# A fused two-layer kernel: the routed experts of layer 1 as sorted 128-row blocks inside attention 1

### What is the reference?

```python
xn = layernorm(x)                                  # 2048 x 128
q, k, v = lowrank(xn, Uq, Vq, bq), ...             # 8 heads of 16
s = softmax(q @ k.T / 4) @ v                       # no mask, 2048 x 2048 a head
scores = softmax(xn @ gate_w.T)                    # 8 experts
w = scores * top2_mask(scores)                     # two of eight experts a row
h = silu(g) * u                                    # g, u: 176 columns each, for every expert
out = sum_e w[:, e] * (h[e] @ down[e].T)
shared = silu(xn @ sg.T) * (xn @ su.T) @ sd.T      # width 352
f = out + sigmoid(xn @ shared_gate.T) * shared
x = x + s * silu(f)
```

### What does the change do?

The expert stage keeps only the eight items of the shared expert. Beside them run 80 maxima (ten an item): those of unit 0 and the first 16 of unit 1. The ranks and slots of layer 1's routed rows are computed there as well; the rows are scattered to their slots in DRAM by 32 indirect DMAs, and 39 blocks of 128 rows are computed inside attention 1, seven a unit, one for every two key blocks. A block has a transpose, four up products (88 columns each), two down products, all in PSUM bank 7 one after the other. Its Silu is built from an exponential (ScalarE), an addition and a reciprocal (DVE) and two products (GpSimd). Its weights come by seven DMAs. The maxima in attention 1 run 1.25 units ahead, in banks 5 and 6; the values add up in bank 4 in every unit. The blocks' results are gathered by 32 indirect DMAs, and the silu of the sum is built on ScalarE and DVE beside the last unit. Loops are unrolled. The diff, cut to its core:

```diff
+        def max_bank(p):
+            return 5 + p % 2
...
+        def max_product(pe, p):
+            if p >= N_MAX:
+                return
+            u, hd, t, kc = max_item(p)
...
+            if p >= 2:
+                pe.wait_ge(MX.mxr, p - 1)
+            PE_.matmul(ps[:, max_bank(p), :], q1s[0:KS1, h0 + hd, q0 + P * t:q0 + P * (t + 1)],
+                       k1s[0:KS1, h0 + hd, kc * GT:(kc + 1) * GT], start=True, stop=True).then_inc(MX.mx, 1)
...
@@ -1313,6 +1327,163 @@
...
+        def b1_rows(pe, i):
+            if i >= NB0:
+                return
+            if i:
+                pe.wait_ge(MG.ex, i)
+            pe.wait_ge(MC.x[i % 4], 16 * (i // 4 + 1))
+            PE_.transpose(ps[:, 7, 0:P], xs[:, i % 4, :], ident[:, :]).then_inc(MC.xT, 1)
+        def b1_up(pe, i):
+            pe.wait_ge(MC.xTc, i + 1)
+            pe.wait_ge(w1[i % 2], 32 + 16 * 7 * (i // 2 + 1))
+            if i:
+                pe.wait_ge(MC.yc, i)
+            for c in range(4):
+                last = PE_.matmul(ps[0:E88, 7, c * P:(c + 1) * P], wup[:, i % 2, c * E88:(c + 1) * E88],
+                                  xsT[:, i % 2, :], start=True, stop=True, skip_group_check=True)
+            last.then_inc(MC.up, 1)
+        def b1_down(pe, i):
+            pe.wait_ge(MC.hid, i + 1)
+            pe.wait_ge(MC.xTc, min(i + 2, NB0))
+            for c in range(2):
+                last = PE_.matmul(ps[:, 7, 0:P], h_at(i)[:, c * P:(c + 1) * P], wdn[0:E88, i % 2, c, :],
+                                  start=(c == 0), stop=(c == 1), skip_group_check=True)
+            last.then_inc(MC.dn, 1)
+        def b1_rows_copy(act, i):
+            if i >= NB0:
+                return
+            act.wait_ge(MC.xT, i + 1)
+            if i >= 2:
+                act.wait_ge(MC.up, i - 1)
+            S_.activation(xsT[:, i % 2, :], ps[:, 7, 0:P], ACT.Copy).then_inc(MC.xTc, 1)
+        def b1_gates(act, i):
+            act.wait_ge(MC.up, i + 1)
+            if i >= 2:
+                act.wait_ge(MC.hid, i - 1)
+            S_.activation(gu_at(i), ps[0:E88, 7, :], ACT.Copy).then_inc(MG.guc, 1)
+            S_.activation(ex_at(i), ps[0:E88, 7, 0:2 * P], ACT.Exp, scale=-1.0).then_inc(MG.ex, 1)
+        def b1_y(act, i):
+            act.wait_ge(MC.dn, i + 1)
+            if i >= 4:
+                act.wait_ge(MC.ys[i % 4], 16 * (i // 4))
+            S_.activation(ys[:, i % 4, :], ps[:, 7, 0:P], ACT.Copy).then_inc(MC.yc, 1)
+        def b1_sigmoid(dve, i):
+            ex = ex_at(i)
+            dve.wait_ge(MG.ex, i + 1)
+            V.tensor_scalar(ex, ex, 1.0, None, ALU.add).then_inc(MG.den, 1)
+            dve.wait_ge(MG.den, 2 * i + 1)
+            V.reciprocal(ex, ex).then_inc(MG.den, 1)
+        def b1_pool(pool, i):
+            gu, ex, h = gu_at(i), ex_at(i), h_at(i)
+            pool.wait_ge(MG.guc, i + 1)
+            if i >= 2:
+                pool.wait_ge(MC.dn, i - 1)
+            G_.tensor_tensor(h, gu[:, 0:2 * P], gu[:, 2 * P:4 * P], ALU.mult).then_inc(MG.gu, 1)
+            pool.wait_ge(MG.gu, i + 1)
+            pool.wait_ge(MG.den, 2 * i + 2)
+            G_.tensor_tensor(h, h, ex, ALU.mult).then_inc(MC.hid, 1)
...
+                return
+            if i < 2:
+                sp.wait_ge(M1.dn, 2 * NG)
+            else:
+                sp.wait_ge(MC.dn, i - 1)
+            e = sp.value_load(eblk[0:1, i:i + 1], min_val=0, max_val=E0 - 1)
+            up = A.up1[ds(e, 1)].rearrange("o d f -> (o d) f")
+            for to, at, w in ((0, 0, P), (P, 2 * P, IR1), (I1, P, P), (I1 + P, 2 * P + UP_AT, IR1)):
...
@@ -1490,44 +1671,45 @@
...
+                for kb in range(NKB):
...
+                    att1_exp(act, n, kb % 2, late, 0)
+                    if kb % 2 == 0:
+                        if kb == 0 and u:
+                            b1_rows_copy(act, PER1 * u)
+                        elif kb == 2 and u == 0:
+                            b1_rows_copy(act, 0)
+                        elif kb >= 4:
+                            b1_rows_copy(act, PER1 * u + kb // 2 - 1)
...
+                    else:
+                        i = PER1 * u + kb // 2 - 2
+                        if kb >= 5 and i < NB0:
+                            b1_y(act, i)
+                    att1_exp(act, n, kb % 2, late, 1)
+                    if kb == 0 and u:
...
+                    if kb % 2 and kb >= 3 and PER1 * u + kb // 2 - 1 < NB0:
+                        b1_gates(act, PER1 * u + kb // 2 - 1)
...
@@ -1570,90 +1753,80 @@
...
+            SHARED_MAX = (64 + AHEAD) // (2 * NG)
+            pe.wait_ge(w1[0], 32)
+            for k in range(2 * NG):
+                e, g = k // NG, k % NG
+                if k == 1:
+                    pe_rank(pe, R1, MC)
+                if k == NG:
+                    pe.wait_ge(w1[1], 32)
+                if k == 0:
+                    pe.wait_ge(s_stk1, 2 * len(PRODUCTS1) * 16 * NG)
...
+                at = [SHARED_MAX * k]
+                def beside():
+                    if at[0] < SHARED_MAX * (k + 1):
+                        max_product(pe, at[0])
+                        at[0] += 1
+                up1(pe, k, g, e, k == 0, beside)
+                if k:
+                    down1(pe, k - 1, (k - 1) % 2, (k - 1) // NG, k <= 2, beside)
+                while at[0] < SHARED_MAX * (k + 1):
+                    beside()
+            down1(pe, 2 * NG - 1, 1, 1, False)
...
+                for kb in range(NKB):
+                    n = NKB * u + kb
+                    p0 = 64 * (u + 1) + AHEAD + NG * kb
+                    last = n + 1 == NKB * NU1
+                    if kb == NKB - 1 and not last:
+                        pe.wait_ge(MX.row, ROW * (u + 2))
+                    if not last:
+                        att1_score(pe, n + 1, (n + 1) // NKB, (n + 1) % NKB, 0)
+                    max_product(pe, p0)
...
+                    if not last:
+                        att1_score(pe, n + 1, (n + 1) // NKB, (n + 1) % NKB, 1)
...
+                    max_product(pe, p0 + 1)
+                    if kb == 0:
+                        if u:
+                            pe.wait_ge(AB.oT, u)
+                        att1_clear(pe, 4)
+                    i = PER1 * u + kb // 2 - 1
+                    if kb % 2 == 0 and (i - 1 < NB0 if kb >= 4 else kb == 0 and 0 < PER1 * u <= NB0):
+                        b1_down(pe, i - 1 if kb else i)
+                    if kb == 1 and u:
+                        pe.wait_ge(MC.yc, min(PER1 * u, NB0))
...
+                    att1_pv(pe, n, kb % 2, 4, 0)
+                    att1_pv(pe, n, kb % 2, 4, 1)
+                    max_product(pe, p0 + 2)
+                    max_product(pe, p0 + 3)
+                    if kb % 2 == 0 and kb >= 2 and i < NB0:
+                        if kb == 2 and u:
+                            pe.wait_ge(AB.o, u)
+                        b1_up(pe, i)
+                    if kb % 2 and (kb > 1 or u == 0):
+                        b1_rows(pe, i + 1)
...
@@ -1678,60 +1852,49 @@
...
+            for k in range(2 * NG):
+                for p in range(10 * k, 10 * k + 6):
+                    max_reduce(dve, p)
...
+                mult1(dve, k, k % 2, k >= 2)
+                if 1 <= k <= 3:
+                    dve_slots(dve, R1, MC, R1_STEPS, 2 * k - 2)
+                    dve_slots(dve, R1, MC, R1_STEPS, 2 * k - 1)
+                for p in range(10 * k + 6, 10 * k + 10):
+                    max_reduce(dve, p)
+                if k:
+                    moe_add(dve, M1, k - 1, 4 - (k - 1) % 2, (k - 1) % NG, gate1, k > 1)
+            moe_add(dve, M1, 2 * NG - 1, 3, NG - 1, gate1, True)
...
+                for kb in range(NKB):
+                    p0 = 64 * (u + 1) + AHEAD + NG * kb
+                    max_reduce(dve, p0)
+                    max_reduce(dve, p0 + 1)
+                    i = PER1 * u + kb // 2 - 2 if kb >= 4 else PER1 * u - 1
+                    if kb % 2 == 0 and kb != 2 and 0 <= i < NB0:
+                        b1_sigmoid(dve, i)
+                    max_reduce(dve, p0 + 2)
+                    max_reduce(dve, p0 + 3)
...
+            dve.wait_ge(MC.gat, 16 * 2 * NT)
+            for g in range(NG):
+                dve_gathered1(dve, g)
+            for g in range(NG):
+                dve_gate(dve, g)
+                if g < NG - 1:
+                    dve_result(dve, g)
             finish(NU1 - 1)
+            dve_result(dve, NG - 1)
```

More of the change, by code:

```diff
@@ L196, in __init__ @@
         self.add = sem(prefix + "_add")
+class GatedSems:
+    def __init__(self, sem, prefix):
+        self.guc = sem(prefix + "_guc")
+        self.ex = sem(prefix + "_ex")
+        self.gu = sem(prefix + "_gu")
+        self.den = sem(prefix + "_den")
+        self.nex = sem(prefix + "_nex")
+        self.fin = sem(prefix + "_fin")
 class RouteSems:
@@ L313, in build @@
         M0, M1 = MoeSems(sem, "m0"), MoeSems(sem, "m1")
-        MB = BlockSems(sem, "mb")
+        MB, MC = BlockSems(sem, "mb"), BlockSems(sem, "mc")
```

(223 more changed lines are left out.)

153 lines of the change are left out of this document (63 added, 90 removed).

### What did one profiled run look like?

One profiled execution on the slowest core, in us unless ns is written; L12 is line 12 of the kernel. 1 busy time (PEld: TensorE's weight loads), 2 busy tenths in 40 slices (PEclk: granted clock), 3 DMA queues, 4 the chain that ended last, 5 costly groups with the idle time before them and its releaser, 6 DMA issues.

```text
span 1342.5 us, 22146 instructions
## 1 busy us (share of the span) xinstructions
PE 1126.8 (84%) x7871; PEld 542.7 (40%) x7871; DVE 745.8 (56%) x1518; ACT 807.7 (60%) x1021; POOL 88.7 (7%) x77
## 2 busy tenths in 40 slices
PE   4767898888887767698446899999899999999998
PEld 3542242122216767565334465555422222222221
DVE  4555523121112333368754578989678888888701
ACT  5566859999994555466344322222356666666797
POOL 1000005400000000044500000000000000000000
PEclk9887979999999888858766899999899999999999
DMA  6000000200005554410029700000000000000000
GB/s 176 1 0 1 1 1 32 70 1 1 1 0 171 153 160 140 127 32 26 8 44 141 108 11 19 10 20 10 1 1 0 1 1 1 1 1 1 2 16 16
DMA packets 47946, 50.65 MB, mean 38 GB/s; under 512 B 6224, under 2 KB 35312, under 8 KB 47856
## 3 DMA queue, kind: packets, MB, share of 16 engines
q1 hardware_dynamic: 45808, 45.24, 13.7%
q0 software_dynamic: 2048, 4.20, 1.0%
HBM read 37.95 MB, written 11.40 MB: 37 GB/s over the span
## 4 chain that ended last, share of the span: by engine, by line
PE 62%; ACT 14%; DVE 12%; issue 10%; DMA 2%; SPq 1%; DVEq 0%; ACTq 0%
PE ps L1244 9%; PE ps L1311 8%; PE ps L1294 7%; PE ps L678 7%; ACT sb_ring L1805 6%; PE ps L887 5%; DVE sb_mxp L1253 4%; PE ps L653 4%; PE ps L1187 3%; PE ps L1064 2%; PE ps L789 2%; DVE sb_acc L904 2%; PE ps L1073 2%; PE ps L1381 1%; DMA sb_xs<-xs_dram 1%
## 5 line engine op out<-in xcount | busy, mean ns | idle before, releaser
L1253 DVE TENSOR_REDUCE sb_mxp<-ps 128x512 f32 (+1 forms) x512 | 326.3, 685 | 71.6 <-PE ps L1244 70.3
L1303 ACT ACTIVATE sb_ring<-ps 128x1024 f32<-128x1024 f32 x256 | 249.3, 1021 | 107.4 <-PE ps L1294 106.5
L1805 ACT ACTIVATE sb_ring<-ps 128x1024 f32<-128x1024 f32 (+1 forms) x288 | 258.1, 976 | 35.6 <-PE ps L653 35.5
L1244 PE MATMUL ps<-sb_stack 96*128 96x512 bf16 (+1 forms) x512 | 183.1, 385 | 8.8 <-DVE sb_mxp L1253 4.8
L1294 PE MATMUL ps<-sb_stack 98*128 98x512 bf16 x512 | 152.6, 384 | 10.9 <-DVE sb_mxp L1253 6.0
L678 PE MATMUL ps<-sb_ring,sb_v_all 128*32 128x512 f32 (+3 forms) x1280 | 153.6, 562 | 7.4 <-DVE sb_ring L665 6.9
L665 DVE TENSOR_TENSOR sb_ring<-sb_ring,sb_tri 128x256 f32<-128x256 f32 (+1 forms) x96 | 49.2, 514 | 194.8 <-ACT sb_ring L1805 194.0
L1311 PE MATMUL ps<-sb_ring,sb_v_all 128*32 128x512 f32 x1024 | 137.3, 607 | 0.0
L653 PE MATMUL ps<-sb_stack 32*128 32x512 f16 (+3 forms) x640 | 100.4, 365 | 34.1 <-ACT sb_ring L1805 27.8
L1187 PE MATMUL ps<-sb_xnT_all,sb_wup 128*128 128x512 f32 (+1 forms) x240 | 124.3, 611 | 5.5 <-ACT sb_pT L1353 2.9
L1244 PEld LDWEIGHTS ps<-sb_stack 96*128 96x128 bf16 (+1 forms) x512 | 44.5, 96 | 174.9 <-DVE sb_mxp L1253 131.4
(11 more groups left out here) (209 smaller groups left out, 1267.1 us busy)
## 6 DMA issues: line engine op xcount, KB each, us to landing
sb_stack<-parts_dram SPq DMA_DIRECT2D x48, 128.0 KB, 6.3
sb_wup<-in_up SPq DMA_DIRECT2D x21, 256.0 KB, 2.8
sb_wdn<-in_dn SPq DMA_DIRECT2D x21, 256.0 KB, 3.1
sb_ring<-in_up SPq DMA_DIRECT2D x19, 256.0 KB, 2.8
sb_ring<-in_dn SPq DMA_DIRECT2D x19, 256.0 KB, 3.1
parts_dram<-sb_pT SPq DMA_DIRECT2D x8, 384.0 KB, 2.7
xs_dram<-sb_zero SPq DMA_DIRECT2D x1, 2496.0 KB, 11.0
sb_xs<-xs_dram SPq DMA_DIRECT2D x39, 64.0 KB, 2.7
```

The source lines that it names most:

```text
L1244: PE_.matmul(ps[:, bank, :], q1s[0:KS1, ds(hd + h0, 1), q0 + P * t:q0 + P * (t + 1)].rearrange("p o q -> p (o q)"), k1s[0:KS1, ds(hd + h0, ...
L1253: V.tensor_reduce(mxp[:, u % 2, ds(4 * hd + t, 1), kc:kc + 1], ps[:, max_bank(t, kc, spare)[0], :].unsqueeze(1), AX.X, ALU.max).then_inc(M ...
L1303: S_.activation(ring[:, 2 * par + w, :], ps[:, 2 * w:2 * w + 2, :].rearrange("p b n -> p (b n)"), ACT.Exp, scale=float(HD1) ** -0.5).then_ ...
L1805: S_.activation(ring[:, 2 * par + u, 0:2 * w].rearrange("p (h q) -> p h q", h=2), ps[:, 2 * u:2 * u + 2, 0:w], ACT.Exp, scale=EXP0).then_i ...
```

### What were the times without the change?

| what | us |
|---|---|
| median of 3 runs | 1346.53 (1340.87 to 1346.84) |
| the profiled execution, its own time | 1344.36 |
| its span | 1342.5 |
| stage 0 to 742: layer 0 and preparation of layer 1 | 742; PE busy 556.49, DVE 304.41, ACT 498.55, granted clock 0.85 |
| stage 742 to 967: experts of layer 1, maxima of units 0 and 1 | 225; PE busy 214.53, DVE 186.04, ACT 52.87, granted clock 0.98 |
| stage 967 to 1285: attention 1, units 0 to 5 and part of 6 | 318; PE busy 304.73, DVE 251.25, ACT 209.57, granted clock 0.99 |
| stage 1285 to 1342: the rest of attention 1 and the store | 57; PE busy 51.03, DVE 4.13, ACT 46.72, granted clock 0.99 |

### What was predicted before the run?

PE and DVE were taken to share the bound before attention 1, and PE to bound attention 1 with DVE close behind. 1346 − 105 + 254 + 9 = 1504 us, put at 1485 for overlap; range 1400 to 1575.

### Faster or slower?

Change in run time: +17.2%.

The changed kernel takes 1575.93 us (median, 1573.17 to 1576.74) against 1346.68 us before: a ratio of 1.172 (95% interval 1.169 to 1.175), 229 us more. The forecast was 1485 us, with a range up to 1575. From the first score product to the last, attention 1 grew from 967.7–1333.3 (365.6 us) to 883.1–1565.1 (682.0 us); it starts 84.6 us earlier and lasts 316 us longer.

The account below looks back on a forecast made before the run.

Parts of the forecast that it names:

- the wait that was forecast: Attention 1: before each down product PE waits for DVE's reduction, addition, reciprocal and GpSimd's product, about 3.8 us a block.
- the price of a block, 6.5 us: Attention 1: each routed block adds about 6.5 us from matmuls, gate wait and copy delay; 39 blocks make 254 us.
- The copy of the rows: Attention 1: ScalarE copies transposed rows between two exponentials, delaying the next scores by about 0.9 us a block.
- Seven matmuls at 1.85 us: Attention 1: a routed block's seven fp32 matmuls cost about 1.85 us of PE, since four take 1.05 us.
- Twelve more key blocks with maxima, 9 us: Attention 1: twelve more key blocks carry maxima, adding about 9 us.
- the pace of 2.84: Attention 1: a key block takes 2.84 us, bound by PE, with DVE's four reductions in 2.48 us close behind.
- 105 us saved in the experts' stage: Stage before attention 1: 32 of 40 items go, eight shared stay with ten maxima each; 225 us becomes about 120.
- that deduction: Whole kernel: some of the waits should overlap, so the sum of 1504 us was lowered to 1485.
- The other side: Attention 1: gate ready before PE asks, a block adds only 1.85 us, 72 in all; about 1322 us; faster 0.07.

### Why was the prediction right in its direction and too low in its size?

**The main cause** of the 229 us that the change cost is the wait that was forecast, with the low clock that follows it. In front of each routed block's down product TensorE waits for a reduction, an addition, a reciprocal of 1.75 us and GpSimd's product of 0.72 us. The value products behind it start only after it, at 1114.0 us in one period, although ScalarE had finished the last exponential ahead of them at 1109.3. In the changed kernel that is 141 us of idle TensorE. With the addition and the reciprocal issued one key block earlier, and nothing else changed, the kernel took 1384.6 instead of 1575.9 us, 191 of the 229 us less, and that wait was 0.0. The forecast had said 3.8 us a block, 148 us, and named the same chain; this step was right. Its 0.6 us for GpSimd's product came from no row of the kernel before; 0.72 was measured.

**The step that failed** is the price of a block, 6.5 us, added up from the matmuls, the wait and a delay by a copy: it had no term for the clock. After the wait TensorE came back at a granted clock of 0.50 (1.2 GHz) for the down, value and following products; over all 39 blocks an instruction of the down product took 438 ns, and 277 in the kernel without the wait. With zero products that kept TensorE busy through the wait, everything else as it was, the clock stayed at 1.00 and the kernel took 1507.1 us: 69 us less, 1.8 a block. The profile before could have warned of it: its first 742 us have a mean granted clock of 0.85, its dense attention 1 has 0.99. The Trainium skill, page "TensorE: Matmul & The Clock Gate", section "HAM oscillation — how this bites in real kernels", tells of a matmul kernel in which TensorE comes back at half clock after every wait for data; the trace agrees, 0.50 after the wait for the gate here.

**The copy of the rows**, transposed rows that ScalarE copies between two exponentials, was priced at 0.9 us a block or 35 us, from no row. Taking that delay out alone was worth nothing: with the copy moved behind the second exponential the kernel took 1573.1 us. A second chain, four reductions in a row, stood close behind and left 0.6 us of gain in a period; the low clock then lasted longer and took 0.56 of it back. This term was too high, and so hid half of the missing term for the clock.

**Seven matmuls at 1.85 us** were a little high: at full clock, by the trace of the kernel with the early gate, the up products take 0.88, the down products 0.45 and the transpose 0.27, together 1.60. Against the kernel without any routed block, in which attention 1 lasts 402 us, the blocks add 280 us to it; 141 of wait, 69 of clock and 39 × 1.60 = 62 of matmuls are 272, so the parts close to within 8 us.

**Twelve more key blocks with maxima, 9 us**, was near for these twelve, which took 11.9 us longer, but it was the only term for the key blocks, and without any routed block attention 1 was 37 us longer than before (402 instead of 365.6). A plain key block with maxima takes 3.14 us instead of 2.84, since TensorE waits for DVE's reductions ahead of the maxima; 60 key blocks lose this and make 18 us. The forecast took the pace of 2.84 over and did not look at the PSUM banks. The maxima have two now; before, ten of a unit's 16 key blocks had three and took 2.84, and the six with two took 3.15 in that same kernel. No run changed the banks alone, so this cause rests on that comparison.

**105 us saved in the experts' stage** became 85. The loads of the stack (the operands of the maxima and scores) hold it up for 25 us, not the 15 that no row had given (TensorE idles from 742 to 767); the 62 instructions of the ranks take 13 us of TensorE at a granted clock of 0.50, not 10; and the eight items take about 102 us, not 95. The trace of the changed kernel shows that stretch (columns: length, busy us of PE, its weight loads, DVE, ScalarE, GpSimd, granted clock, DMA share, GB/s):

```profile
742.00:767.00 25.00, 0.05 (x1) 0.08 (x1) 2.46 (x24) 0.00 (x0) 0.00 (x0) 0.50 0.94 122
...
786.00:793.00 7.00, 7.00 (x34) 7.00 (x34) 0.00 (x0) 0.00 (x0) 0.00 (x0) 0.50 0.00 0
```

The sum with measured terms: 1346.7 − 85 + 280 + 37 = 1579, against 1576 measured. The forecast's sum was 1504, and it was then lowered by 19 us for overlap that no row showed. So the 91 us between 1485 and 1576 come from four places of like size: 26 from the block's price (280 instead of 254, the clock's 69 against the copy's 35 and the slightly high wait and matmuls, with 8 that no part accounts for), 28 from the key blocks, 20 from the experts' stage and 19 from that deduction, 93 in all. The missing clock is the largest single one of the errors.

**The other side**, 1322 us if a block cost only its matmuls, was not reached even with the wait gone. At 1384.6 us a period of two key blocks and a routed block takes 8.5 us; TensorE is busy for 7.28 of it and DVE for 6.94, and TensorE still waits 1.23 us for a reduction that stands behind the reciprocal.

### What carries over to other kernels?

Work that is hung into a dense in-order stream costs its busy time only if its operands are ready when the stream gets there: follow the chain of each operand through the other engines' program order, and put its producers one step earlier rather than just in front. A wait on TensorE can have two prices, the wait and the slower products after it, and the second must stand in the sum: here waits of 3.6 us cost 69 beside 141 us, while waits of 1.2 us in the kernel with the early gate left the clock at 1.00. Two waits that end close together are not simply added: here taking one out alone gained nothing. And a pace read from one key block holds for that kind of key block only; look for the other kinds in the same trace before taking it over.

### What did the runs show of the hardware?

- Products of zeros are enough to hold TensorE's clock: 16 of them in each of 39 waits raised the granted clock of attention 1 from 0.80 to 1.00 and made the kernel 69 us faster, with more work and the same wait.
- The stretch at the low clock has no fixed length: with the rows copied later, the granted clock over the 4.0 us that follow the wait is 0.50 and in the next 1.7 us still 0.57, where the changed kernel has 0.50 and 0.91, and the up product took 1.63 instead of 1.07 us. The wait ahead was 3.62 us in both. Why the stretch lasts longer there is open.
- VectorE's reciprocal kept the rate that the forecast had read from two small sizes: 178 ns for 4 elements and 653 for 80, then 1749 for 256 and 3352 for 512 in the changed kernel, close to 6.25 ns for each further element, while an addition over 256 elements took 279 ns.
